# Two attention blocks on eight cores: the group statistics of images 2 to 7 by block transpositions and sums on VectorE and small operations on GpSimd, in place of TensorE's averaging products

## The chip, the cores and the metric

The kernel runs on the eight cores of one Trainium2 chip. Every core does the same work on four images of its own, and the cores exchange nothing. The metric is the device time of one execution in microseconds, that of the slowest core.

## The reference

The input x has the shape (32, 128, 32, 32): 32 images of 128 channels and 1024 positions. Two blocks follow on each other. Each normalises its input by groups of channels (32 groups of 4 channels in the first block, 8 groups of 16 in the second), forms queries, keys and values by 128x128 matrices, attends over all 1024 positions of an image, and adds the projected result to its input:

```
mean = jnp.mean(xg, axis=(2, 3, 4), keepdims=True)
var = jnp.var(xg, axis=(2, 3, 4), keepdims=True)
xn = ((xg - mean) * jax.lax.rsqrt(var + EPS)).reshape(b, c, h, w)
xn = xn * gamma[None, :, None, None] + beta[None, :, None, None]
...
q, k, v = x_r @ Wq.T + bq, x_r @ Wk.T + bk, x_r @ Wv.T + bv
attn = jax.nn.softmax(jnp.einsum('bnc,bmc->bnm', q, k) * c ** (-0.5), axis=-1)
out = jnp.einsum('bnm,bmc->bnc', attn, v)
return x + (out @ Wo.T + bo)
```

EPS is 1e-5, all arithmetic is float32.

## The kernel before

A core's work is eight passes, numbered f = 0 to 7 and called images 0 to 7 in what follows: its four images through the first block (0 to 3), then the same four through the second (4 to 7). Channels lie on the 128 partitions, the 1024 positions along the free axis. An image's attention is done in eight tiles of 128 queries. For a tile TensorE forms 128x1024 scores in one of two PSUM buffers (`ps_scores`), VectorE takes the row maxima (`maxima`, L1027), ScalarE the exponentials with their row sums (L562), VectorE the reciprocal of the sums (L1035), and the probabilities are divided on ScalarE (L569) or GpSimd (`divide`, L432). TensorE then transposes them by 128x128 blocks into `ps_trans` (L785), ScalarE writes the high part of the transposed tile (`probs_t_high`, L549), VectorE the low part (`probs_t_low`, L1043), and TensorE multiplies them with the values into `ps_out` (`split_product`, L671 to L673). Products in full precision are thus made of three products of high and low parts. After eight such products of one half of the queries VectorE adds bias and input and writes the block's result (`output`, L1057), which frees `ps_out` for the other half.

The engines run their own instruction lists, written out in order, and meet only by semaphores. All follow one pipeline. After a hand-written opening, step a (1 to 8) has eight slots. In slot s TensorE makes the scores of tile s of image a, the transpositions and products of a tile that lies six slots back, and a piece of the front of image a + 1: its statistics in slots 1 to 3, its normalisation, and from slot 5 on the projections of its queries and values (`project`, into `ps_front`). The tables `AT_END`, `BEHIND_TRANSPOSES` and `BEHIND_SCORES` say behind which work of which slot TensorE does such a piece. `ORDER`, derived from them, counts the uses of `ps_front`. In step 1 the slots begin at 3 and the statistics lie one slot later (`late`).

The statistics go as follows. In slot 1 VectorE makes the mean and the variance of each channel (`bn_stats`, L923, and `bn_aggr`, L930, in `mean_var`). TensorE multiplies the means with a 128x128 matrix of group averages (`average("mean", f)`, L685), at the end of slot 1. VectorE takes each channel's distance from its group's mean and adds its square to the channel's variance (`spreads`, L942 to L945), first thing in slot 2. TensorE averages these over the groups (`average("var", f)`, L685), behind the transpositions of slot 2. VectorE adds EPS (`variance`, L953), GpSimd raises it to the power -0.5 (`reciprocal_spread`, L426, one column), and in slot 3 VectorE forms the factor `gain` and the summand `shift` of the normalisation (`gain_and_shift`, L962 and L964), ahead of the output of the half before. ScalarE and GpSimd then write the normalised image (`hn`, L440, its high part, L518, and its low part, L458).

On GpSimd the power stands ahead of the division of tile 1, the normalisation, the low half of `hn`, the division of tile 3, the other low half and the division of tile 5.

Of the kernel before, what the change touches and what calls it, by code (L numbers as in the profile page):

```python
# [23 lines left out]
BATCH, C, SIDE = 32, 128, 32  # L24
# [8 lines left out]
STEPS = 2 * IMAGES  # L33
BN = 6
HIGH, LOW = 0, 1
LARGEST = 3.4028234663852886e38
# [11 lines left out]
def by_pool(a):  # L48
# [20 lines left out]
WARM = (9, 3, 1, 6)  # L69
BEHIND_TRANSPOSES = {}  # L70
AT_END = {}
# [17 lines left out]
for _f in range(2, STEPS):  # L89
    if _f > 2:  # L90
        AT_END[_f - 1, 1] = (_f, "mean")
    BEHIND_TRANSPOSES[_f - 1, 2 + late(_f - 1)] = (_f, "var")
    AT_END[_f - 1, 5] = (_f, "q0")
    AT_END[_f - 1, 6] = (_f, "v0")
    AT_END[_f - 1, 7] = (_f, "q1")
    AT_END[_f, 0] = (_f, "v1")
    BEHIND_SCORES[_f, 1] = (_f, "v2")


def front_order():  # L100

    order = [(0, "mean"), (0, "var")] + list(IN_OPENING)
    for a in range(1, STEPS):
        for slot in range(TILES):
            order += [at[a, slot] for at in (BEHIND_SCORES, BEHIND_TRANSPOSES, AT_END) if (a, slot) in at]
    return order
# [10 lines left out]
def two_blocks(nc, x, weights, vectors, out):  # L117
    ctx = ExitStack()
    with ctx:
# [41 lines left out]
        bn = sb("bn", [P, 2 * BN])  # L161
        mean_var = sb("mean_var", [P, 2])
        neg_mean = sb("neg_mean", [P, 1])
        mean_off = sb("mean_off", [P, 1])
# [46 lines left out]
        stats_chain = sem("stats_chain")  # L211
        rstd_ready = sem("rstd_ready")
        norm_ready = sem("norm_ready")
        row_term_ready = sem("row_term_ready")
# [9 lines left out]

        STATS, NORM = 6, 2
        SETUP_PE, SETUP_ACT, SETUP_DVE = 2, 2, 5

        def wait(eng, semaphore, value):

            if value > 0:  # L230
                eng.wait_ge(semaphore, value)

        def vector(l, name):
# [103 lines left out]
        def made_before(a, slot):  # L337

            item = AT_END.get((a, slot - 1) if slot else (a - 1, TILES - 1))
            return item if item and item[1] != "mean" else None  # L340

# [59 lines left out]
        def _(pool):  # L401
# [9 lines left out]
            for l in (0, 1):  # L411
                groups, size = GROUPS[l], C // GROUPS[l]
                av = averager[l][:, :].rearrange("p (g s) -> p g s", g=groups)

                pool.affine_select(out=av, in_=av, compare_op=ALU.is_ge, fill=0.0, base=0,
                                   pattern=[[-size, groups], [0, size]], channel_multiplier=1) \
                    .then_inc(consts_made, 1)
                pool.wait_ge(consts_made, 6 + 2 * l)
                pool.affine_select(out=av, in_=av, compare_op=ALU.is_ge, fill=0.0, base=size - 1,
                                   pattern=[[size, groups], [0, size]], channel_multiplier=-1) \  # L420
                    .then_inc(consts_made, 1)

            def reciprocal_spread(f):

                pool.wait_ge(stats_chain, STATS * (f + 1))
                pool.tensor_tensor(rstd[:, :], var_eps[:, :], minus_half[:, :], ALU.pow).then_inc(rstd_ready, 1)  # L426

            def divide(n, parity, tile):
# [54 lines left out]
            def step(a, parity, before, now, after):  # L483
                if now:
                    first_, second, third = by_pool(a)
                    if after:
                        reciprocal_spread(a + 1)
                    divide(8 * a + first_, parity, first_)
                    if after:
                        normalised(a + 1, after.source, 0)  # L490
                        normalised(a + 1, after.source, 1)
                        low_hn(a + 1, 0)
                    divide(8 * a + second, parity, second)
                    if after:
                        low_hn(a + 1, 1)
                    divide(8 * a + third, parity, third)
# [143 lines left out]
        def _(pe):  # L640
# [5 lines left out]
            def fold_scores(l):  # L646

                pe.wait_ge(score_weights_loaded[l], 16)
                if l == 1:

                    pe.wait_ge(front_emptied, use(2, "var") + 1)
                scores_, _ = setup_banks(l)
# [161 lines left out]
            def opening(zero, one, two):  # L814
# [38 lines left out]
                products(0, 0, 7)  # L853
                average("mean", 2)
                scores(10, 1, 1, 2)
# [11 lines left out]
            def step(a, parity, before, now, after):  # L867
                def make(item):
                    if item and item[1] in ("mean", "var"):
                        average(item[1], item[0])  # L870
                    elif item:
                        project(item[1], item[0])

                for slot in slots(a):
# [8 lines left out]
                    make(BEHIND_TRANSPOSES.get((a, slot)))  # L883
                    if has_products(slot, before, now):
# [10 lines left out]
        def _(dve):  # L895
# [30 lines left out]
            def statistics_together(f):  # L926

                dve.wait_ge(stats_chain, STATS * f + 2)
                dve.sem_inc(dve_passed, 1)
                dve.bn_aggr(mean_var[:, :], bn[:, :]).then_inc(stats_chain, 1)  # L930

            def statistics(f, work):

                statistics_of_half(f, work, 0)
                statistics_of_half(f, work, 1)
                statistics_together(f)

            def spreads(f):
# [18 lines left out]
            def gain_and_shift(f, block):  # L957

                if f == 0:
                    dve.wait_ge(vectors_loaded, 16)  # L960
                dve.wait_ge(rstd_ready, f + 1)
                dve.tensor_tensor(gain[:, :], rstd[:, :], vector(block, "gamma"), ALU.mult).then_inc(norm_ready, 1)  # L962
                dve.wait_ge(norm_ready, NORM * f + 1)
                dve.scalar_tensor_tensor(shift[:, :], neg_mean[:, :], gain[:, :], vector(block, "beta"),  # L964
                                         ALU.mult, ALU.add).then_inc(norm_ready, 1)
# [94 lines left out]
            def opening(zero, one, two):  # L1060
# [54 lines left out]
                low_values("v2", 1)  # L1115
                statistics_together(2)
                maxima(9, 1, 1, 1)
                low_probs_half(0, 7, one, 0)
                spreads(2)
                low_probs_half(0, 7, one, 1)  # L1120
# [11 lines left out]
            def step(a, parity, before, now, after):  # L1132
                for slot in slots(a):
                    since = slot - 1 - late(a) if after else None
                    if since == 1 and a > 1:
                        spreads(a + 1)
                    if since == 2:
# [13 lines left out]
                    if after and slot == 1:  # L1151
                        statistics(a + 1, after)
# [48 lines left out]
```

## Time and profile before

| | us |
|---|---|
| median of three runs | 282.68 (282.65 to 285.85) |
| the profiled execution | 285.02 |
| its span, first to last instruction of the slowest core | 283.2 |
| spans of the eight cores | 280.0 to 283.2 |

The profile is that of one execution, taken on the slowest of the eight cores (core 7). Its times are microseconds from the first instruction unless marked ns. Engines: PE is TensorE, PEld its loading of weights, DVE VectorE, ACT ScalarE, POOL GpSimd. A row of the timeline gives the start, the duration, the engine, the line, the operation, output<-input, the shape, the count and, in brackets, idle time before it with what ended it. The starts of TensorE's rows in the timeline are earlier than in the chain, because products overlap there and are laid end to end in the chain.

### The profile page before, as it was taken

To read this page: it belongs to the slowest core of one execution; us is meant where nothing else is said; L and a number is where in the kernel's file an instruction comes from. 1 tells how busy PE (TensorE), PEld (TensorE's weight loads), DVE (VectorE), ACT (ScalarE), POOL (GpSimd) and SP (SyncE) were. 2 spreads that over 40 slices of the span, in tenths; PEclk is the share of its full clock that TensorE was granted. 3 is DMA by queue.
4 is the path that set the end of the run, shared out by engine and by line. 5 is a ranking of instruction groups with operands and counts; after the bars stand their busy time and mean duration, and the time that the engine had idled before them with its cause. 6 is when DMAs were issued, how large, how long until landed. Compare 5 with 4: busy or idle time off the path is not lost.

```text
span 283.2 us, 4390 instructions; the slowest of 8 cores (280.0 to 283.2 us)
## 1 busy us (share of the span) xinstructions
PE 277.1 (98%) x1553; PEld 236.1 (83%) x1553; DVE 221.2 (78%) x487; ACT 210.1 (74%) x352; POOL 71.6 (25%) x82
## 2 busy tenths in 40 slices
PE   7999999999999999999999999999999999999994
PEld 7978888888888888888888888888888888888882
DVE  2799877688897779878797888977798786977662
ACT  1458766888769886788769887698867887679741
POOL 3539500640045100640036100451006400111000
PEclk9998889999999999999999999999999999999999
DMA  6700000000000000000000000001000010000100
GB/s 172 199 1 2 0 2 1 0 2 0 1 3 0 0 0 2 0 1 2 1 0 2 0 0 2 0 0 46 33 0 2 0 74 0 2 0 2 75 37 37
DMA packets 2181, 5.00 MB, mean 18 GB/s; under 512 B 368, under 2 KB 880, under 8 KB 2160
## 3 DMA queue, kind: packets, MB, share of 16 engines
q1 hardware_dynamic: 2160, 4.73, 5.3%
q8 instruction: 12, 0.20, 0.3%
q14 instruction: 9, 0.07, 0.1%
HBM read 2.63 MB, written 2.10 MB: 17 GB/s over the span
## 4 chain that ended last, share of the span: by engine, by line
PE 95%; DVE 2%; POOL 0%; issue 0%; POOLq 0%; DVEq 0%
PE ps_trans L785 19%; PE ps_out L671 11%; PE ps_out L673 11%; PE ps_out L672 10%; PE ps_scores L755 10%; PE ps_scores L756 10%; PE ps_scores L758 10%; PE ps_front L716 5%; PE ps_scores L644 2%; PE ps_scores L785 1%; PE ps_front L672 1%; PE ps_front L673 1%; PE ps_front L671 1%; PE ps_front L685 1%; PE ps_out L716 1%
## 5 line engine op out<-in xcount | busy, mean ns | idle before, releaser
L549 ACT ACTIVATE probs_t_high<-ps_trans 128x512 fp32r<-128x512 f32 x120 | 65.2, 596 | 32.0 <-PE ps_trans L785 29.5
L1027 DVE CUSTOM_DVE_ANT_0 ps_scores<-ps_scores,row_term 128x1024 f32<-128x1024 f32 x62 | 76.1, 1228 | 10.5 <-PE ps_scores L758 9.5
L1043 DVE TENSOR_TENSOR probs_t_low<-ps_trans,probs_t_high 128x512 fp32r<-128x512 f32 x120 | 77.1, 683 | 8.2 <-ACT probs_t_high L549 7.3
L562 ACT ACTIVATE probs<-ps_scores,neg_max 128x1024 f32<-128x1024 f32 x62 | 69.5, 1120 | 3.3 <-DVE neg_max L1027 3.3
L785 PE MATMUL ps_trans<-identity,probs 128*128 128x128 f32 x480 | 62.7, 274 | 0.0
L785 PEld LDWEIGHTS ps_trans<-identity,probs 128*128 128x128 f32 x480 | 56.2, 141 | 7.3 <-issue 0.2
L671 PE MATMUL ps_out<-probs_t_high,v_high 128*128 128x512 f32 x128 | 55.9, 437 | 0.0
L673 PE MATMUL ps_out<-probs_t_high,v_low 128*128 128x512 f32 x128 | 50.5, 394 | 0.0
L672 PE MATMUL ps_out<-probs_t_low,v_high 128*128 128x512 f32 x128 | 50.4, 393 | 0.0
L755 PE MATMUL ps_scores<-hn_s_high,g_high 128*128 128x512 f32 x122 | 50.3, 412 | 0.0
L756 PE MATMUL ps_scores<-hn_s_low,g_high 128*128 128x512 f32 x122 | 48.3, 396 | 0.0
L432 POOL TENSOR_SCALAR probs<-probs,inv_sum 128x1024 f32<-128x1024 f32 x28 | 31.4, 1125 | 49.5 <-DVE inv_sum L1035 49.5
L569 ACT ACTIVATE probs<-probs,inv_sum 128x1024 f32<-128x1024 f32 x36 | 41.3, 1147 | 0.5 <-DVE inv_sum L1035 0.5
L758 PE MATMUL ps_scores<-hn_s_high,g_low 128*128 128x512 f32 x122 | 38.2, 395 | 0.0
L426 POOL TENSOR_TENSOR rstd<-var_eps,minus_half 128x1 f32<-128x1 f32 x8 | 4.5, 556 | 117.5 <-DVE var_eps L953 117.5
L673 PEld LDWEIGHTS ps_out<-probs_t_high,v_low 128*128 128x128 f32 x128 | 24.1, 188 | 5.7
L758 PEld LDWEIGHTS ps_scores<-hn_s_high,g_low 128*128 128x128 f32 x122 | 23.3, 191 | 5.2
L671 PEld LDWEIGHTS ps_out<-probs_t_high,v_high 128*128 128x128 f32 x128 | 24.3, 190 | 3.7 <-DVE probs_t_low L1043 0.5
L672 PEld LDWEIGHTS ps_out<-probs_t_low,v_high 128*128 128x128 f32 x128 | 24.4, 191 | 2.9
L756 PEld LDWEIGHTS ps_scores<-hn_s_low,g_high 128*128 128x128 f32 x122 | 23.3, 191 | 4.2
L755 PEld LDWEIGHTS ps_scores<-hn_s_high,g_high 128*128 128x128 f32 x122 | 23.3, 191 | 4.1
L458 POOL TENSOR_TENSOR hn_s_low<-hn,hn_s_high 128x512 fp32r<-128x512 f32 x15 | 19.6, 1305 | 14.9 <-ACT hn_s_high L518 14.7
(133 smaller groups left out, 283.2 us busy)
## 6 DMA issues: line engine op xcount, KB each, us to landing
image<-in_x SPq DMA_DIRECT2D x3, 512.0 KB, 8.3
out<-result SPq DMA_DIRECT2D x3, 512.0 KB, 2.9
image<-in_x SPq DMA_DIRECT2D x2, 256.0 KB, 3.2
w_raw<-in_weights SPq DMA_DIRECT2D x4, 128.0 KB, 4.6
out<-result SPq DMA_DIRECT2D x2, 256.0 KB, 2.4
column<-in_vectors SPq DMA_DIRECT2D x1, 6.0 KB, 3.5
```

Of the source, the lines that this page charges most:

```text
L549: act.activation(probs_t[slot % 2][HIGH][:, part], trans_banks(slot, now)[:, part], ACT.Copy) \
L562: act.activation(probs[parity][:, tile, :], scores_banks(a, tile)[:, :], ACT.Exp, scale=-1.0, bias=neg_max[parity][:, tile:tile + 1], accu ...
L569: act.activation(probs[parity][:, tile, :], probs[parity][:, tile, :], ACT.Copy, scale=inv_sum[parity][:, tile:tile + 1]).then_inc(act_div ...
L671: pe.matmul(ps, stationary[HIGH], moving[HIGH], start=start, stop=False)
L672: pe.matmul(ps, stationary[HIGH], moving[LOW], start=False, stop=False)
L673: return pe.matmul(ps, stationary[LOW], moving[HIGH], start=False, stop=stop)
L755: pe.matmul(ps, queries[HIGH], hn_split[parity][HIGH][:, keys], start=True, stop=False)
L756: pe.matmul(ps, queries[HIGH], hn_split[parity][LOW][:, keys], start=False, stop=False)
L758: mm = pe.matmul(ps, queries[LOW], hn_split[parity][HIGH][:, keys], start=False, stop=True)
L785: mm = pe.transpose(trans_banks(slot, now)[:, at:at + P], probs[parity][:, 4 * half + j, key:key + P], identity[:, :])
L1027: dve.tensor_tensor_reduce(out=banks[:, :], in0=banks[:, :], in1=row_term[parity][:, tile:tile + 1].broadcast_to([P, N]), scale=-1.0, scal ...
L1043: dve.tensor_tensor(low_part[:, part], trans_banks(slot, now)[:, part], high_part[:, part].bitcast(F32), ALU.subtract).then_inc(trans_empt ...
```

## The change

For images 2 to 7 the two averaging products go. VectorE aggregates mean and variance into columns 0 and 32 of a zeroed 128x64 tile (`gather`) and transposes it by blocks of 32x32, so that the 32 channels of a block lie along the free axis; a sum over the channels of each group follows. GpSimd forms the mean with its sign turned, the distances, their squares and the spreads, four operations on 128x32; VectorE sums the spreads over the groups; GpSimd scales them and adds EPS, and raises them to the power -0.5 over 128x32, each group's value read once for every channel of it. A second transposition by blocks brings the factor and the mean back to one column each. Images 0 and 1 keep the old way.

```diff
-              "v0"), (1, "q0"), (1, "v1"), (1, "v2"), (2, "mean"), (1, "q1"))
+              "v0"), (1, "q0"), (1, "v1"), (1, "v2"), (1, "q1"))
...
-    if _f > 2:
-        AT_END[_f - 1, 1] = (_f, "mean")
-    BEHIND_TRANSPOSES[_f - 1, 2 + late(_f - 1)] = (_f, "var")
...
+            def group_squares(f, block):
+
+                sums, means = each_of_group(group_sum, block), by_group(gathered, 0, block)
+                pool.wait_ge(group_sums_ready, f - 1)
+                pool.tensor_scalar(by_group(gather_back, 1, block), sums, -1.0 / group_size(block), 1.0, ALU.mult,
+                                   ALU.mult).then_inc(group_chain, 1)
+                pool.wait_ge(group_chain, CHAIN * (f - 2) + 1)
+                pool.tensor_tensor(by_group(group_off, 0, block), by_group(gather_back, 1, block), means,
+                                   ALU.add).then_inc(group_chain, 1)
...
+            def group_reciprocals(f, block):
+
+                groups = BLOCK // group_size(block)
+                pool.wait_ge(group_spread_sums_ready, f - 1)
+                pool.tensor_scalar(group_var[:, 0:groups], group_spread_sum[:, 0:groups], 1.0 / group_size(block),
+                                   EPS, ALU.mult, ALU.add).then_inc(group_chain, 1)
+                pool.wait_ge(group_chain, CHAIN * (f - 2) + 4)
+                pool.tensor_tensor(by_group(gather_back, 0, block), each_of_group(group_var, block),
+                                   by_group(minus_halves, 0, block), ALU.pow).then_inc(terms_ready, 1)
...
                     if after:
-                        reciprocal_spread(a + 1)
+                        group_squares(a + 1, after.block)
+                        group_reciprocals(a + 1, after.block)
                     divide(8 * a + first_, parity, first_)
...
+            def statistics_gathered_in_rows(f):
...
+                dve.bn_aggr(gather[:, 0:2 * BLOCK:BLOCK], bn[:, :]).then_inc(stats_chain, 1)
+                dve.wait_ge(stats_chain, stats_before(f) + 3)
+                dve.transpose(gathered[:, :], gather[:, :]).then_inc(statistics_gathered, 1)
+                dve.wait_ge(statistics_gathered, f - 1)
+                block = f // IMAGES
+                dve.tensor_reduce(out=group_sum[:, 0:BLOCK // group_size(block)], in_=by_group(gathered, 0, block),
+                                  op=ALU.add, axis=mybir.AxisListType.X).then_inc(group_sums_ready, 1)
...
             def gain_and_shift(f, block):
...
+                if f < 2:
+                    dve.wait_ge(rstd_ready, f + 1)
+                else:
+                    dve.wait_ge(terms_ready, f - 1)
+                    dve.transpose(scattered[:, :], gather_back[:, :]).then_inc(terms_scattered, 1)
+                    dve.wait_ge(terms_scattered, f - 1)
+                    inverse, mean = scattered[:, 0:1], scattered[:, BLOCK:BLOCK + 1]
...
-                    if since == 1 and a > 1:
-                        spreads(a + 1)
+                    if since == 1:
+                        spread_sums(a + 1)
...
-                    if since == 1:
-                        variance(a + 1)
```

Where the instructions stand now is shown at three places of step a = 4, which prepares image 5. VectorE around the end of slot 1 and the start of slot 2, before:

```order
L930 BN_AGGR mean_var<-bn 128x2 [waits stats_chain]
L990 TENSOR_SCALAR row_term<-ps_front,r_bias 128x2 [waits front_high]
L999 TENSOR_TENSOR v_low<-ps_front,v_high 128x256 [waits front_high]
L1027 ISA ps_scores,neg_max<-ps_scores,row_term 128x1024 [waits row_term_ready,scores_ready]
L1027 ISA neg_max 128x1
L1043 TENSOR_TENSOR probs_t_low<-ps_trans,probs_t_high 128x512 [waits trans_high] x2
L942 TENSOR_TENSOR mean_off<-mean_var,ps_front 128x1 [waits front_filled]
L943 TENSOR_SCALAR neg_mean<-ps_front 128x1
L945 SCALAR_TENSOR_TENSOR spread<-mean_off,mean_var 128x1 [waits stats_chain]
L1035 RECIPROCAL inv_sum<-row_sum 128x1 [waits exp_done]
```

and after:

```order
L1007 BN_AGGR gather<-bn 128x2 [waits stats_chain]
L1009 STREAM_TRANSPOSE gathered<-gather 128x64 [waits stats_chain]
L1012 TENSOR_REDUCE group_sum<-gathered 128x2 [waits statistics_gathered]
L1081 TENSOR_SCALAR row_term<-ps_front,r_bias 128x2 [waits front_high]
L1090 TENSOR_TENSOR v_low<-ps_front,v_high 128x256 [waits front_high]
L1118 ISA ps_scores,neg_max<-ps_scores,row_term 128x1024 [waits row_term_ready,scores_ready]
L1118 ISA neg_max 128x1
L1134 TENSOR_TENSOR probs_t_low<-ps_trans,probs_t_high 128x512 [waits trans_high] x2
L1019 TENSOR_REDUCE group_spread_sum<-group_spread 128x2 [waits group_spreads_ready]
L1126 RECIPROCAL inv_sum<-row_sum 128x1 [waits exp_done]
```

The transposition and the sum over the groups stand directly behind the aggregation, ahead of the row terms, the maxima and the low parts of the tile; the three operations of `spreads` have become one sum.

VectorE from slot 2's maxima to the output of slot 3 (`between`), before:

```order
L1027 ISA ps_scores,neg_max<-ps_scores,row_term 128x1024 [waits row_term_ready,scores_ready]
L1027 ISA neg_max 128x1
L953 TENSOR_SCALAR var_eps<-ps_front 128x1 [waits front_filled,front_emptied]
L1043 TENSOR_TENSOR probs_t_low<-ps_trans,probs_t_high 128x512 [waits stats_chain,trans_high]
L1043 TENSOR_TENSOR probs_t_low<-ps_trans,probs_t_high 128x512 [waits trans_high]
L962 TENSOR_TENSOR gain<-rstd,column 128x1 [waits rstd_ready]
L964 SCALAR_TENSOR_TENSOR shift<-neg_mean,gain,column 128x1 [waits norm_ready]
L1035 RECIPROCAL inv_sum<-row_sum 128x1 [waits exp_done]
L1057 SCALAR_TENSOR_TENSOR between<-ps_out,b_out,image 128x512 [waits pv_done]
```

and after:

```order
L1118 ISA ps_scores,neg_max<-ps_scores,row_term 128x1024 [waits row_term_ready,scores_ready]
L1118 ISA neg_max 128x1
L1134 TENSOR_TENSOR probs_t_low<-ps_trans,probs_t_high 128x512 [waits trans_high] x2
L1050 STREAM_TRANSPOSE scattered<-gather_back 128x64 [waits terms_ready]
L1053 TENSOR_TENSOR gain<-scattered,column 128x1 [waits terms_scattered]
L1055 SCALAR_TENSOR_TENSOR shift<-scattered,gain,column 128x1 [waits norm_ready]
L1126 RECIPROCAL inv_sum<-row_sum 128x1 [waits exp_done]
L1148 SCALAR_TENSOR_TENSOR between<-ps_out,b_out,image 128x512 [waits pv_done]
```

`variance` is gone from between the maxima and the low parts; the second transposition, which waits for GpSimd's terms, stands ahead of `gain`, and with it ahead of the output.

GpSimd in the same step, from the statistics to the first low half of `hn`, before:

```order
L426 TENSOR_TENSOR rstd<-var_eps,minus_half 128x1 [waits stats_chain]
L432 TENSOR_SCALAR probs<-probs,inv_sum 128x1024 [waits inv_sum_ready]
L440 TENSOR_SCALAR hn<-between,gain,shift 128x512 [waits norm_ready] x2
L458 TENSOR_TENSOR hn_s_low<-hn,hn_s_high 128x512 [waits hn_high_ready,hn_ready]
L432 TENSOR_SCALAR probs<-probs,inv_sum 128x1024 [waits inv_sum_ready]
L458 TENSOR_TENSOR hn_s_low<-hn,hn_s_high 128x512 [waits hn_high_ready,hn_ready]
```

and after:

```order
L473 TENSOR_SCALAR gather_back<-group_sum 128x32 [waits group_sums_ready]
L476 TENSOR_TENSOR group_off<-gather_back,gathered 128x32 [waits group_chain]
L479 TENSOR_TENSOR group_square<-group_off 128x32 [waits group_chain]
L482 TENSOR_TENSOR group_spread<-group_square,gathered 128x32 [waits group_chain]
L489 TENSOR_SCALAR group_var<-group_spread_sum 128x2 [waits group_spread_sums_ready]
L492 TENSOR_TENSOR gather_back<-group_var,minus_halves 128x32 [waits group_chain]
L499 TENSOR_SCALAR probs<-probs,inv_sum 128x1024 [waits inv_sum_ready]
L507 TENSOR_SCALAR hn<-between,gain,shift 128x512 [waits norm_ready] x2
L525 TENSOR_TENSOR hn_s_low<-hn,hn_s_high 128x512 [waits hn_high_ready,hn_ready]
```

In place of one power of one column stand five small operations and a power of 32 columns, in a chain, ahead of the same division.

## Rows read from the trace of the kernel before

**Rows 1.** The page, headline and part 1: busy us, share, instructions.
```profile
PE 277.1 (98%) x1553; PEld 236.1 (83%) x1553; DVE 221.2 (78%) x487; ACT 210.1 (74%) x352; POOL 71.6 (25%) x82
```

**Rows 2.** The page, part 4: the chain that ended last, by engine.
```profile
PE 95%; DVE 2%; POOL 0%; issue 0%; POOLq 0%; DVEq 0%
```

**Rows 3.** The chain in order of time, 137 to 156 us: start, us, what.
```profile
140.76 0.87 PE ps_trans L785 x8
...
144.64 0.87 PE ps_trans L785 x8
...
148.50 0.87 PE ps_trans L785 x8
...
152.16 0.87 PE ps_trans L785 x8
...
149.13 0.48 PE L671 MATMUL ps_out<-probs_t_high,v_high 128*128 128x512 f32 x1
```

**Rows 4.** Timeline of VectorE, image 5: start, us, operation, idle before.
```profile
141.27 0.21 DVE L930 BATCH_NORM_AGGREGATE mean_var<-bn 128x2 f32<-128x12 f32 x1
...
144.15 0.15 DVE L942 TENSOR_TENSOR mean_off<-mean_var,ps_front 128x1 f32<-128x1 f32 x1
...
144.47 0.16 DVE L1035 RECIPROCAL inv_sum<-row_sum 128x1 f32<-128x1 f32 x1
...
145.83 0.15 DVE L953 TENSOR_SCALAR var_eps<-ps_front 128x1 f32<-128x1 f32 x1
146.14 1.29 DVE L1043 TENSOR_TENSOR probs_t_low<-ps_trans,probs_t_high 128x512 fp32r<-128x512 f32 x2 [0.16 <-DVE var_eps L953]
147.34 0.41 DVE L962 TENSOR_TENSOR gain<-rstd,column 128x1 f32<-128x1 f32 x1
147.79 0.22 DVE L964 SCALAR_TENSOR_TENSOR shift<-neg_mean,gain,column 128x1 f32<-128x1 f32 x1
...
148.00 0.73 DVE L1057 SCALAR_TENSOR_TENSOR between<-ps_out,b_out,image 128x512 f32<-128x512 f32 x1
```

**Rows 5.** Timelines of VectorE and TensorE in the tail.
```profile
271.73 0.75 DVE L1057 SCALAR_TENSOR_TENSOR result<-ps_out,b_out,between 128x512 f32<-128x512 f32 x1 [0.35 <-PE ps_out L673]
...
272.53 0.50 PE L671 MATMUL ps_out<-probs_t_high,v_high 128*128 128x512 f32 x1
```

**Rows 6.** VectorE's group of 128x128 by line: xcount, busy us, mean ns, idle.
```profile
L901 DVE SCALAR_TENSOR_TENSOR g_t_low<-ps_front,g_t_high 128x128 fp32r<-128x128 f32 x1 | 0.3, 292 | 1.6 <-ACT ext_t L513 1.6
```

**Rows 7.** GpSimd's groups by line and form: xcount, busy us, mean ns, idle.
```profile
L432 POOL TENSOR_SCALAR probs<-probs,inv_sum 128x1024 f32<-128x1024 f32 x28 | 31.3, 1122 | 49.6 <-DVE inv_sum L1035 49.6
L458 POOL TENSOR_TENSOR hn_s_low<-hn,hn_s_high 128x512 fp32r<-128x512 f32 x15 | 19.6, 1305 | 14.9 <-ACT hn_s_high L518 14.7
L440 POOL TENSOR_SCALAR hn<-between,gain,shift 128x512 f32<-128x512 f32 x8 | 6.1, 763 | 1.5 <-DVE shift L964 1.5
...
L426 POOL TENSOR_TENSOR rstd<-var_eps,minus_half 128x1 f32<-128x1 f32 x8 | 4.4, 554 | 117.6 <-DVE var_eps L953 117.6
...
L403 POOL MEMSET minus_half<- 128x1 f32 x1 | 0.1, 98 | 0.3 <-POOLq L1179 0.3
```

**Rows 8.** Timeline of GpSimd, image 5.
```profile
146.08 0.55 POOL L426 TENSOR_TENSOR rstd<-var_eps,minus_half 128x1 f32<-128x1 f32 x1 [19.04 <-DVE var_eps L953]
146.62 1.13 POOL L432 TENSOR_SCALAR probs<-probs,inv_sum 128x1024 f32<-128x1024 f32 x1
```

**Rows 9.** The tile gain, all eight images: ns min/median/max.
```profile
L962 DVE TENSOR_TENSOR gain<-rstd,column x8: 156/400/407, 9.1 to 213.4; 128x1 f32<-128x1 f32 x8
```

**Rows 10.** Timelines of VectorE and TensorE, step a = 1.
```profile
46.62 0.21 DVE L1035 RECIPROCAL inv_sum<-row_sum 128x1 f32<-128x1 f32 x2
...
50.63 0.40 DVE L962 TENSOR_TENSOR gain<-rstd,column 128x1 f32<-128x1 f32 x1
...
52.98 1.28 DVE L1043 TENSOR_TENSOR probs_t_low<-ps_trans,probs_t_high 128x512 fp32r<-128x512 f32 x2
...
56.62 1.03 PE L785 MATMUL ps_trans<-identity,probs 128*128 128x128 f32 x8
```

More of the change, by code:

```diff
@@ L34 @@
 BN = 6
+BLOCK = 32
 HIGH, LOW = 0, 1
@@ L104, in front_order @@
         for slot in range(TILES):
-            order += [at[a, slot] for at in (BEHIND_SCORES, BEHIND_TRANSPOSES, AT_END) if (a, slot) in at]
+            order += [at[a, slot] for at in (BEHIND_SCORES, AT_END) if (a, slot) in at]
     return order
@@ L162, in two_blocks @@
         mean_var = sb("mean_var", [P, 2])
+        gather = sb("gather", [P, 2 * BLOCK])
+        gathered = sb("gathered", [P, 2 * BLOCK])
+        gather_back = sb("gather_back", [P, 2 * BLOCK])
+        scattered = sb("scattered", [P, 2 * BLOCK])
+        group_sum = sb("group_sum", [P, BLOCK])
+        group_off = sb("group_off", [P, BLOCK])
+        group_square = sb("group_square", [P, BLOCK])
+        group_spread = sb("group_spread", [P, BLOCK])
+        group_spread_sum = sb("group_spread_sum", [P, BLOCK])
+        group_var = sb("group_var", [P, BLOCK])
+        minus_halves = sb("minus_halves", [P, BLOCK])
         neg_mean = sb("neg_mean", [P, 1])
@@ L231, in wait, with stats_before, group_size, by_group @@
                 eng.wait_ge(semaphore, value)
+        def stats_before(f):
+            return STATS * min(f, 2) + 3 * max(f - 2, 0)
+        def group_size(block):
+            return C // GROUPS[block]
+        def by_group(buffer, at, block):
+            return buffer[:, at * BLOCK:(at + 1) * BLOCK].rearrange("p (g s) -> p g s", s=group_size(block))
+        def each_of_group(buffer, block):
+            size = group_size(block)
+            return buffer[:, 0:BLOCK // size].rearrange("p (g s) -> p g s", s=1).broadcast_to([P, BLOCK // size, size])
         def vector(l, name):
@@ L339, in made_before @@
             item = AT_END.get((a, slot - 1) if slot else (a - 1, TILES - 1))
-            return item if item and item[1] != "mean" else None
+            return item
         def setup_banks(l):
@@ L421, in _ @@
                     .then_inc(consts_made, 1)
+            pool.memset(gather[:, :], 0.0).then_inc(consts_made, 1)
+            pool.memset(minus_halves[:, :], -0.5).then_inc(consts_made, 1)
+            pool.wait_ge(consts_made, CONSTS + 2)
             def reciprocal_spread(f):
@@ L868, in make @@
                 def make(item):
-                    if item and item[1] in ("mean", "var"):
-                        average(item[1], item[0])
-                    elif item:
+                    if item:
                         project(item[1], item[0])
@@ L936, in statistics, with spread_sums @@
                 statistics_together(f)
+            def statistics_gathered_in_rows(f):
+                if f == 2:
+                    dve.wait_ge(consts_made, CONSTS + 2)
+                dve.wait_ge(stats_chain, stats_before(f) + 2)
+                dve.bn_aggr(gather[:, 0:2 * BLOCK:BLOCK], bn[:, :]).then_inc(stats_chain, 1)
[5 more added lines that the diff above has]
+                                  op=ALU.add, axis=mybir.AxisListType.X).then_inc(group_sums_ready, 1)
+            def spread_sums(f):
+                block = f // IMAGES
+                dve.wait_ge(group_spreads_ready, f - 1)
+                dve.tensor_reduce(out=group_spread_sum[:, 0:BLOCK // group_size(block)],
+                                  in_=by_group(group_spread, 0, block), op=ALU.add, axis=mybir.AxisListType.X)                     .then_inc(group_spread_sums_ready, 1)
             def spreads(f):
@@ L957, in gain_and_shift @@
             def gain_and_shift(f, block):
+                inverse, mean = rstd[:, :], neg_mean[:, :]
                 if f == 0:
                     dve.wait_ge(vectors_loaded, 16)
-                dve.wait_ge(rstd_ready, f + 1)
-                dve.tensor_tensor(gain[:, :], rstd[:, :], vector(block, "gamma"), ALU.mult).then_inc(norm_ready, 1)
+                if f < 2:
[5 more added lines that the diff above has]
+                    inverse, mean = scattered[:, 0:1], scattered[:, BLOCK:BLOCK + 1]
+                dve.tensor_tensor(gain[:, :], inverse, vector(block, "gamma"), ALU.mult).then_inc(norm_ready, 1)
                 dve.wait_ge(norm_ready, NORM * f + 1)
-                dve.scalar_tensor_tensor(shift[:, :], neg_mean[:, :], gain[:, :], vector(block, "beta"),
+                dve.scalar_tensor_tensor(shift[:, :], mean, gain[:, :], vector(block, "beta"),
                                          ALU.mult, ALU.add).then_inc(norm_ready, 1)
@@ L1151, in step @@
                     if after and slot == 1:
-                        statistics(a + 1, after)
+                        statistics_of_half(a + 1, after, 0)
+                        statistics_of_half(a + 1, after, 1)
+                        statistics_gathered_in_rows(a + 1)
                     if (a, slot) in BEHIND_SCORES:
```

24 lines of the change are left out of this document (17 added, 7 removed).

## The prediction

> **What bounds the kernel now.** I read the page's engine totals first, then the chain of waits by engine, then the same chain in order of time over three tiles of one image, and last the timelines of VectorE and GpSimd beside it. TensorE is busy 277.1 of 283.2 us, VectorE 221.2, GpSimd 71.6 [rows 1], and the chain that ended last is TensorE for 95% [rows 2]. In the middle of an image (image 5, whose statistics are made at step a = 4) the chain has no gap at all: from one tile's transpositions to the next are 3.88, 3.86 and 3.66 us [rows 3]. So any work that leaves TensorE shortens the kernel, if nothing else becomes late. The question is how near the other engines are to being late, and VectorE is near in this very stretch: from the aggregation at 141.27 to the output at 148.00 its rows follow on each other with one idle 0.16 us (those that matter stand in [rows 4]). That output releases ps_out for the products that TensorE begins at 149.13 [rows 3, 4]; it ends at 148.73. Where TensorE does wait for such an output, in the tail, it starts 0.05 us after it (271.73 + 0.75, then 272.53) [rows 5]. VectorE therefore has 149.13 - 148.73 - 0.05 = 0.35 us to spare there, and no more.
>
> **What leaves TensorE.** Twelve averaging products (two for each of images 2 to 7). Of the three tiles above, the two that hold one of them each (image 5's means at the end of slot 1, its spreads in slot 2) are 3.88 and 3.86 us long, the third, which holds none, 3.66 [rows 3]: 0.22 and 0.20 us for one, what it adds to the product behind it included; I take 0.22. 12 x 0.22 = 2.6 us is all that the change can give back, 0.9% of the time.
>
> **What VectorE loses and gains.** Out go the two groups of small rows: mean_off to the next reciprocal, 144.15 to 144.47, so 0.32 us, and var_eps with the wait behind it, 145.83 to 146.14, so 0.31 us [rows 4]. In come four instructions an image. The two transpositions of 128x64 and the two sums of 128x32 have no row in this trace; below them stand 128x1 operations (0.15 us), above them a 128x128 one (0.29 us) [rows 4, 6]. I take 0.22 and 0.18, being between in columns, and 0.04 for VectorE waiting on itself (gain ends 147.75, shift starts 147.79 [rows 4]). Behind the aggregation this is 0.04 + 0.22 + 0.04 + 0.18, about 0.5 us, in front of row_term, maxima and the low parts of tile 1. Tile 2 then loses 0.32 and gains 0.13 to 0.18, and var_eps is gone: VectorE is level again at the end of tile 2. The low parts of tile 1, which TensorE's next transpositions wait for, end as mean_off starts, at 144.15, and would come at about 144.7; the transpositions' second half wants them near 144.85 (144.64, less 0.22 saved, and half of 0.87 on [rows 3]): that still fits. With the bounds instead, 0.15 or 0.29 for each of the four, the end of tile 2 moves by 0.2 us either way, which is inside the 0.35 only just.
>
> **What GpSimd gets.** Instead of one power of 128x1, five small operations and a power of 128x32, in a chain. For a small operation the nearest rows are a memset of 128x1 at 0.10 us and a TENSOR_SCALAR, 0.763 us for 512 columns and 1.122 for 1024 [rows 7]: 0.70 ns a column and 0.40 us that don't depend on the size. I take 0.40. The first four run from 142.06 (the sums at 141.96, and 0.10 us from VectorE to GpSimd, as var_eps's end at 145.98 to rstd's start at 146.08 [rows 4, 8]) to about 143.8. VectorE asks for them at 144.65, so they are hidden with 0.9 us to spare. At 1 us each they would come about 1.5 us late, which is the other end of that cost.
>
> The second pair is not hidden: the sum of spreads ends at 144.83, the scaling runs from 144.93 to 145.33, the power starts at 145.37. All hangs on how long a power takes for 32 columns; the trace has it only for one column, 554 ns in the mean of eight [rows 7]. Below, a column costs no more than in the two-input row (1305 ns for 512, 2.55 ns each): 554 ns + 31 x 2.55 ns = 0.63 us. Above, only a memset's 0.098 us is fixed and 456 ns come again for each column: 0.098 + 32 x 0.456 = 14.7 us. Between these far ends I go by the row of the power itself and the 0.40 us found for TENSOR_SCALAR: 554 - 404 = 150 ns a column, 0.404 + 32 x 0.150 = 5.2 us. A power is much arithmetic per column, and 128x1 is already one column on every partition, so nothing in these rows says that further columns ride along for nothing.
>
> One thing more hangs behind the power. GpSimd's next instruction is a division that is ready, and gain takes 400 ns in the middle of the eight against 156 in the opening [rows 9]. At image 5 it starts at 147.34 and ends at 147.75, and the division runs from 146.62 to 147.75 [rows 4, 8]: gain ends with the division. (The Trainium skill, page "SBUF — State Buffer", section "SBUF: two separate sides", says that an operation of VectorE with two SBUF inputs and one of GpSimd exclude each other for their whole length, whichever starts first; the trace agrees, 0.41 us instead of 0.16. By that rule gain cannot end before the division behind the power does.) So gain ends 1.13 us after a long power.
>
> **The sum.** With 5.2 us the power ends at 150.57, and VectorE, through with tile 2 at about 147.4, waits 3.2 us for it; the division runs to 151.70, gain ends there, and the output ends 0.98 us later as before (147.75 to 148.73), at 152.68. TensorE starts its products at 152.73 in place of 149.13: +3.6 us, in which the 0.44 us saved is already spent. That is so in five steps, a = 2 to 6: +18.0 us. Step a = 1 asks for gain one tile later: the sum of spreads stands ahead of the reciprocals of 46.62 and ends near 46.8, the power would start at 47.3 and end at 52.5, gain at 53.7 in place of 51.03; the low parts of that tile move from 52.98 to 55.6, and TensorE's transpositions start at 56.62 [rows 10]. The fold of the second block's weights lies between and hides nearly all of it: -0.4 + 0.3, about -0.1 us. The total is +17.9 us. The profiled execution took 285.02 us with a span of 283.2, and the median of the runs is 282.68; the difference added to the median gives 300.6 us. Nothing else becomes late: the division of tile 3 and the low halves of hn wait for shift and move with it, but what needs them, the projections at the end of slot 5 and the transpositions of slot 6, stands behind the delayed products on TensorE and moves as far.
>
> **Rivals.**
> The power is short (not slower). Price by the lower bound, 0.63 us: it ends at 146.0, the division is over at 147.1 before VectorE asks, gain takes 0.16 instead of 0.41 and the transposition's 0.26 takes that place. The output stays at 148.73, TensorE starts at 148.78: -0.35 in five steps, -0.44 in the first, -2.2 us, so 280.5. It decides where the power is below 1.6 us (gain then ends at 148.10, which costs exactly what was saved); up to 2.8 us the time stays within 2%. For it speaks that 128x1 may be nearly all fixed cost; against it, that a memset of 128x1 takes 98 ns and the power 554. The Trainium skill, page "GPSIMD Engine Reference", section "Performance versus the Vector engine", gives 2.6 cycles per element for an operation with two inputs at 1.2 GHz: by that alone, as an estimate, 32 columns are 0.07 us more than one, and this rival would be the forecast; the 1305 ns row agrees for a subtraction, and no run here shows it for a power.
> The power is longer yet. At 14.7 us each of the six steps has some 9.5 more: 17.9 + 57, so 357. For it speaks that GpSimd's small rows are near 0.1 us, so that nearly all of 554 would be the power; against it the 0.40 us found in the larger rows. At 8.5 us it would be 320, at 11 us 336 (six times 3.3 or 5.8 more).
> VectorE is the bound with a short power: each of its four new instructions at 0.29 and GpSimd's at 0.55, the 0.35 us are gone and the time is 282 to 284, no change.
>
> **How the numbers follow.** A power of 2.8 to 8.5 us, the forecast: 0.40, with 288 to 320 as its own range. Above 8.5 us: 0.18. Below 2.8 us, by the first or third rival: 0.39. Faster by over 2% needs 5.7 us where 2.6 are to be had: 0.03, kept for a tail or a clock that I don't see. About 2% is what a measurement of this kernel can tell from no change. So faster 0.03, same 0.39, slower 0.58. The range reaches from the short power, 280.3, to a power of about 11 us, 336; some 0.13 is left out, nearly all above.
>
> **What would show it.** In the profile after: L685 only in images 0 and 1; the transpositions of tiles 1 to 3 evenly about 3.65 us apart where no wait is; the power on 128x32 as a row of its own in GpSimd's groups (5 us, or 0.6); VectorE's second transposition with idle time before it, released by the power; TensorE's products of tile 3 with idle time before them, released by the output; gain ending with the division. The prediction is wrong if the power's row is below 2 us, and wrong in mechanism if it is long and VectorE doesn't wait for it, or if TensorE waits in tile 1 or 2 instead.

## The result, and the profile after

The changed kernel takes 310.75 us in the median of its runs where the kernel before takes 282.66: a ratio of 1.096, with a 95% interval of 1.087 to 1.104. That is 28.1 us more. The forecast was 300.6, so 17.9 more. Some executions are slow, with a lower granted clock on some of the cores (324.71 us here, 359.38 with the power twice), and the ratios here and below are taken over the fast ones; since those of the kernel before gather near 282.6 and near 285.5 us, 1.096 is not the quotient of the two medians.

The page of the profile after, its engine totals (busy us, share of the span, instructions), its row of granted clocks and the chain that ended last:

```profile
PE 283.8 (92%) x1529; PEld 237.7 (77%) x1529; DVE 225.3 (73%) x487; ACT 211.9 (69%) x352; POOL 108.0 (35%) x114
...
PEclk9999999999879999799998999869999799999999
...
PE 71%; DVE 14%; POOL 11%; ACT 2%; issue 1%; POOLq 0%; DVEq 0%; ACTq 0%
```

TensorE issues 24 instructions fewer (two for each of the twelve averaging products), but its share of the chain has gone from 95% [rows 2] to 71%. GpSimd, which had no share, now has 11%, all of it the power. The clock row has dips in the middle of the run, one for each of steps 2 to 6.

GpSimd's groups by line and form (count, busy us, mean ns, idle before):

```profile
L492 POOL TENSOR_TENSOR gather_back<-group_var,minus_halves 128x32 f32<-128x32 f32 x6 | 32.6, 5434 | 0.5
...
L476 POOL TENSOR_TENSOR group_off<-gather_back,gathered 128x32 f32<-128x32 f32 x6 | 1.5, 254 | 0.5
...
L467 POOL TENSOR_TENSOR rstd<-var_eps,minus_half 128x1 f32<-128x1 f32 x2 | 1.1, 572 | 8.8 <-DVE var_eps L1037 8.8
```

The power of 128x32 takes 5.43 us, an addition of the same shape 0.25. The group of the power of one column beside it is that of [rows 7].

Step a = 4, which prepares image 5 as in [rows 4, 8]. VectorE's timeline:

```profile
154.88 1.28 DVE L1134 TENSOR_TENSOR probs_t_low<-ps_trans,probs_t_high 128x512 fp32r<-128x512 f32 x2
159.41 0.25 DVE L1050 STREAM_TRANSPOSE scattered<-gather_back 128x64 f32<-128x64 f32 x1 [3.25 <-POOL gather_back L492]
159.69 0.91 DVE L1053 TENSOR_TENSOR gain<-scattered,column 128x1 f32<-128x1 f32 x1
...
160.85 0.73 DVE L1148 SCALAR_TENSOR_TENSOR between<-ps_out,b_out,image 128x512 f32<-128x512 f32 x1
```

GpSimd's:

```profile
153.95 5.43 POOL L492 TENSOR_TENSOR gather_back<-group_var,minus_halves 128x32 f32<-128x32 f32 x1
159.48 1.12 POOL L499 TENSOR_SCALAR probs<-probs,inv_sum 128x1024 f32<-128x1024 f32 x1
```

and TensorE's:

```profile
156.80 1.03 PE L853 MATMUL ps_trans<-identity,probs 128*128 128x128 f32 x8
161.64 0.80 PE L739 MATMUL ps_out<-probs_t_high,v_high 128*128 128x512 f32 x1 [3.80 <-DVE between L1148]
162.23 0.63 PE L740 MATMUL ps_out<-probs_t_low,v_high 128*128 128x512 f32 x1
162.66 0.63 PE L741 MATMUL ps_out<-probs_t_high,v_low 128*128 128x512 f32 x1
```

The reader is to see one chain in them. VectorE is through with tile 2 at 156.2 and waits 3.25 us for the power. The division follows the power at once, from 159.48 to 160.60, and gain, which has nothing else to wait for, ends with it. The output ends at 161.58, and TensorE starts at 161.64 after a wait of 3.80 us. The same wait stands in each of steps 2 to 6 (3.7 to 3.8 us).

The first product then takes 0.80 us and those behind it 0.63, and from the second on each starts 0.43 us after the last, where products are 0.23 apart in the kernel before. TensorE's stretches of one microsecond there (length, busy us and count, granted clock, DMA share, GB/s):

```profile
157.00:158.00 1.00, 0.84 (x8) 1.00 0.00 0
158.00:159.00 1.00, 0.00 (x0) 1.00 0.00 0
...
162.00:163.00 1.00, 1.00 (x3) 0.50 0.00 0
163.00:164.00 1.00, 1.00 (x4) 0.50 0.00 0
164.00:165.00 1.00, 1.00 (x5) 0.68 0.00 0
165.00:166.00 1.00, 1.00 (x7) 1.00 0.06 16
```

Behind the wait TensorE works at half of its clock, 1.2 GHz in place of 2.4. At this step that lasts until about 164.6. In steps 2, 4 and 5 the clock falls during the wait, in steps 3 and 6 only 0.3 and 0.6 us after work has begun again. In the five steps TensorE works at 0.50 for about 5.3, 3.4, 3.0, 5.9 and 3.4 us, 21.0 us in all. A product that starts 0.43 us after the last in place of 0.23 loses 0.20 of 0.43 us, so an estimate from these spacings is 9.8 us lost. The forecast had no term for it.

### The profile page after: what moved, and what is told of

It reads as the page before. It is cut to its first block, busy times and chain, and to the rows that moved or that the text cites. A ratio compares the mean times of both kernels' runs of the same rounds, so it can differ in the third digit from the quotient of the medians.

```text
span 308.8 us, 4346 instructions; the slowest of 8 cores (307.0 to 308.8 us)
## 1 busy us (share of the span) xinstructions
PE 283.8 (92%) x1529; PEld 237.7 (77%) x1529; DVE 225.3 (73%) x487; ACT 211.9 (69%) x352; POOL 108.0 (35%) x114
## 4 chain that ended last, share of the span: by engine, by line
PE 71%; DVE 14%; POOL 11%; ACT 2%; issue 1%; POOLq 0%; DVEq 0%; ACTq 0%
PE ps_trans L853 12%; POOL gather_back L492 11%; PE ps_out L739 9%; PE ps_out L741 8%; PE ps_out L740 8%; PE ps_scores L823 7%; PE ps_scores L824 7%; PE ps_scores L826 7%; PE ps_front L784 3%; PE ps_scores L712 2%; DVE probs_t_low L1134 2%; DVE ps_scores L1118 2%; DVE bn L987 2%; DVE gain L1053 2%; DVE v_low L1090 1%
## 5 line engine op out<-in xcount | busy, mean ns | idle before, releaser
L739 PE MATMUL ps_out<-probs_t_high,v_high 128*128 128x512 f32 x128 | 58.0, 453 | 18.9 <-DVE between L1148 11.3
L741 PE MATMUL ps_out<-probs_t_high,v_low 128*128 128x512 f32 x128 | 52.7, 412 | 0.0
L740 PE MATMUL ps_out<-probs_t_low,v_high 128*128 128x512 f32 x128 | 52.3, 409 | 0.0
L823 PE MATMUL ps_scores<-hn_s_high,g_high 128*128 128x512 f32 x122 | 51.2, 420 | 0.0
L824 PE MATMUL ps_scores<-hn_s_low,g_high 128*128 128x512 f32 x122 | 49.5, 406 | 0.0
L492 POOL TENSOR_TENSOR gather_back<-group_var,minus_halves 128x32 f32<-128x32 f32 x6 | 32.6, 5434 | 0.5
L741 PEld LDWEIGHTS ps_out<-probs_t_high,v_low 128*128 128x128 f32 x128 | 25.3, 198 | 6.1
L823 PEld LDWEIGHTS ps_scores<-hn_s_high,g_high 128*128 128x128 f32 x122 | 24.2, 199 | 4.9
L740 PEld LDWEIGHTS ps_out<-probs_t_low,v_high 128*128 128x128 f32 x128 | 25.4, 199 | 3.2
L473 POOL TENSOR_SCALAR gather_back<-group_sum 128x32 f32<-128x32 f32 x6 | 1.3, 216 | 72.9 <-DVE group_sum L1012 72.9
```

The costliest lines, as they stand in the source:

```text
L492: pool.tensor_tensor(by_group(gather_back, 0, block), each_of_group(group_var, block), by_group(minus_halves, 0, block), ALU.pow).then_inc ...
L739: pe.matmul(ps, stationary[HIGH], moving[HIGH], start=start, stop=False)
L740: pe.matmul(ps, stationary[HIGH], moving[LOW], start=False, stop=False)
L741: return pe.matmul(ps, stationary[LOW], moving[HIGH], start=False, stop=stop)
L823: pe.matmul(ps, queries[HIGH], hn_split[parity][HIGH][:, keys], start=True, stop=False)
L824: pe.matmul(ps, queries[HIGH], hn_split[parity][LOW][:, keys], start=False, stop=False)
```

## The experiments

What there is to tell apart: whether the power alone holds the time or the rest of the change as well; what the excess of 10 us over the forecast is; and whether gain is long because of the division. All edits are to the changed kernel.

**A multiplication in place of the power.** The factor of the normalisation is then not the reference's.

```diff
-                                   by_group(minus_halves, 0, block), ALU.pow).then_inc(terms_ready, 1)
+                                   by_group(minus_halves, 0, block), ALU.mult).then_inc(terms_ready, 1)
```

> The power over 128x32 is replaced by a multiplication of the same shape, so the factor of the normalisation is not what the reference computes. Theory (the power alone holds the time: VectorE waits for it, TensorE waits for VectorE's output, and the granted clock falls after each such wait): the multiplication takes about 0.25 us, as the other operations of 128x32 in the profile after (0.24 to 0.25), no wait is left, the granted clock stays at 1.00 after step 2, and the time is 280 to 281.5 us, below the kernel before by what the averaging products cost. Rival (VectorE is the bound in slots 1 to 3 by its added transpositions and sums, whatever the power takes): TensorE still waits for the output in slot 3, 0.3 us or more in each of five steps, and the time is 282.5 to 284.

Measured: 280.4 us, 0.988 of the kernel before (0.982 to 0.994). The chain in order of time around slots 1 to 3 of step 4 (start, us, what):

```profile
137.12 0.87 PE ps_trans L853 x8
...
140.76 0.98 PE ps_trans L853 x8
...
144.52 0.87 PE ps_trans L853 x8
...
148.15 0.87 PE ps_trans L853 x8
```

The tiles are 3.64, 3.76 and 3.63 us apart, where [rows 3] have 3.88, 3.86 and 3.66. The first products of tiles 2 and 3 of step 4 start at 141.50 and 145.15, 3.65 us apart; in the changed kernel they start at 153.95 and 161.64, so one wait delays TensorE by 4.04 us (4.0 in each of the five steps). So all that the change costs hangs on the power; without it the change returns 2.3 us against the median of 282.66. Only the 0.98 in place of 0.87 is left of the third rival: in slot 2 TensorE waits about 0.1 us in the middle of the transpositions.

**The power over the groups alone.**

```diff
-                pool.tensor_tensor(by_group(gather_back, 0, block), each_of_group(group_var, block),
-                                   by_group(minus_halves, 0, block), ALU.pow).then_inc(terms_ready, 1)
+                pool.tensor_tensor(group_rstd[:, 0:groups], group_var[:, 0:groups], minus_halves[:, 0:groups],
+                                   ALU.pow).then_inc(group_chain, 1)
+                pool.wait_ge(group_chain, CHAIN * (f - 2) + 5)
+                pool.tensor_scalar(by_group(gather_back, 0, block), each_of_group(group_rstd, block), 1.0, 1.0, ALU.mult,
+                                   ALU.mult).then_inc(terms_ready, 1)
```

> The power is taken over the groups alone (8 columns for images 2 and 3, 2 for the others) and a multiplication by 1 on GpSimd spreads it to 32 columns. Theory (the power costs by the column): on the line through 554 ns for one column and 5.43 us for 32, 157 ns a column, 8 columns take 1.65 us and 2 columns 0.71; with 0.25 for the spreading the factor is there before VectorE asks for it, and the time is 280 to 282 us. Rival (what costs is reading each group's value several times, or a fixed part of a power of several columns): the power still takes over 4 us or the spreading takes it over, and the time is over 300.

Measured: 281.2 us, 0.990 (0.986 to 0.994). GpSimd's groups:

```profile
L493 POOL TENSOR_TENSOR group_rstd<-group_var,minus_halves 128x8 f32<-128x8 f32 x2 | 3.3, 1660 | 0.2
L493 POOL TENSOR_TENSOR group_rstd<-group_var,minus_halves 128x2 f32<-128x2 f32 x4 | 2.8, 711 | 0.3
...
L496 POOL TENSOR_SCALAR gather_back<-group_rstd 128x32 f32<-128x32 f32 x6 | 1.3, 218 | 0.5
```

One, two, eight and 32 columns take 554, 711, 1660 and 5434 ns. They lie on one line, 397 ns and 157.4 ns a column, within 5 ns. This power costs by the column, and reading a group's value several times costs nothing of note: the spreading, which reads the same way, takes 0.22 us.

**Products that fill TensorE's wait.** Nobody reads what they write.

```diff
+                    if after and a > 1 and slot == 3:
+                        pe.wait_ge(front_emptied, use(a, "v2") + 1)
+                        for _ in range(14):
+                            pe.matmul(ps_front[:, 0:P], identity[:, :], identity[:, :], start=True, stop=True)
                     if has_products(slot, before, now):
                         products(a, parity, slot)
```

> The changed kernel with 14 products of the identity with itself (two instructions each, about 0.22 us) into the idle ps_front, ahead of TensorE's products of slot 3 in steps 2 to 6, where it waits 3.8 us; nobody reads them. Theory (the six products after a wait take 2.9 us in place of 1.4 because the clock was granted at half after the wait): TensorE's wait falls to about 0.7 us, the clock stays at 1.00, the output comes at the same time as before, and five times 1.5 us go: 302 to 304 us. Rival (those products are slow for another reason, such as what else runs then): they stay slow, and the time is 310 to 311.

Measured: 301.2 us, 1.065 of the kernel before (1.056 to 1.073), 9.6 us less than the changed kernel. TensorE's timeline at step 4:

```profile
153.78 3.29 PE L951 MATMUL ps_front<-identity 128*128 128x128 f32 x28
157.73 0.50 PE L739 MATMUL ps_out<-probs_t_high,v_high 128*128 128x512 f32 x1 [0.65 <-DVE between L1152]
158.07 0.39 PE L740 MATMUL ps_out<-probs_t_low,v_high 128*128 128x512 f32 x1
158.30 0.39 PE L741 MATMUL ps_out<-probs_t_high,v_low 128*128 128x512 f32 x1
```

and its stretches from step 4 on:

```profile
140.00:180.00 40.00, 39.31 (x232) 1.00 0.00 1
180.00:220.00 40.00, 39.28 (x232) 1.00 0.04 14
220.00:260.00 40.00, 39.31 (x229) 1.00 0.04 14
```

The power still takes 5.43 us and VectorE still waits 3.3 us for it; TensorE is merely not idle, and its clock stays at 1.00. All but 0.6 us of the excess over the forecast goes. By the starts of the products in the two profiles, the changed kernel falls behind this one by 2.5, 1.6, 1.4, 2.7 and 1.5 us behind its five waits, 9.6 in sum. That is more than the 7.5 us expected, which took the 1.5 us of six slow products as the loss of every step; in steps 2 and 5 the slow stretch reached far into the scores and the next transpositions.

**The first division behind the normalisations.**

```diff
-                    divide(8 * a + first_, parity, first_)
+                    if not after:
+                        divide(8 * a + first_, parity, first_)
                     if after:
                         normalised(a + 1, after.source, 0)
                         normalised(a + 1, after.source, 1)
+                        divide(8 * a + first_, parity, first_)
```

> The changed kernel with GpSimd's first division put behind the two normalisations, so that nothing runs on GpSimd between the power and shift. Theory (gain takes 0.9 us because the division behind the power holds it off): gain takes 0.16 us, VectorE's output comes 0.7 us earlier in five steps, TensorE's wait is 3.1 us in place of 3.8, and the time is 306 to 308 us. Rival (gain is long for another reason, its input coming from the transposition before it): gain stays at 0.9 us and the time at 310 to 311.

Measured: 305.7 us, 1.077 (1.069 to 1.085), 5.0 less than the changed kernel. VectorE's timeline at step 4:

```profile
157.98 0.25 DVE L1052 STREAM_TRANSPOSE scattered<-gather_back 128x64 f32<-128x64 f32 x1 [3.24 <-POOL gather_back L492]
158.26 0.16 DVE L1055 TENSOR_TENSOR gain<-scattered,column 128x1 f32<-128x1 f32 x1
```

Gain takes 0.16 us with nothing running on GpSimd, and TensorE's waits fall from 3.8 to 3.0 or 3.1 us. Five times 0.75 us are 3.7 of the 5.0. Of the rest, some 0.4 us lie in step 1 by the starts of its products. TensorE works at half clock for 19.8 us in place of 21.0, some 0.6 us by the estimate above. No run separates these two parts.

**Gain one slot later, with the long power kept.**

```diff
-                    if since == 2:
+                    if since == (2 if a == 1 else 3):
                         gain_and_shift(a + 1, after.block)
...
-                    if after and slot == 3 + late(a):
+                    if after and slot == 4:
```

> The changed kernel with the power of 128x32 kept, and gain and shift asked for one slot later in steps 2 to 6 (slot 4, behind the output of slot 3), ScalarE's normalisation one slot later too. Theory (the power costs time only because VectorE stands waiting for it ahead of the output): the power of 5.4 us ends while VectorE does the work of slot 3, TensorE doesn't wait, the clock stays at 1.00, and the time is 280 to 282 us. Rival (a long power on GpSimd costs wherever it stands, by holding VectorE off or by what stands behind it on GpSimd, the divisions and the low halves of hn): 290 us or more.

Measured: 281.0 us, 0.992 (0.989 to 0.996). In the timelines of GpSimd and VectorE the power runs from 146.55 to 151.98. VectorE comes to ask for it only then, and TensorE waits for no output:

```profile
146.55 5.43 POOL L492 TENSOR_TENSOR gather_back<-group_var,minus_halves 128x32 f32<-128x32 f32 x1
...
148.98 0.73 DVE L1148 SCALAR_TENSOR_TENSOR between<-ps_out,b_out,image 128x512 f32<-128x512 f32 x1
...
152.02 0.24 DVE L1050 STREAM_TRANSPOSE scattered<-gather_back 128x64 f32<-128x64 f32 x1
152.29 0.92 DVE L1053 TENSOR_TENSOR gain<-scattered,column 128x1 f32<-128x1 f32 x1
```

A power of 5.4 us costs nothing where nobody stands waiting for it. Gain is still held off by the division (0.92), and that costs nothing either, as no output stands behind it in slot 4.

**The power twice.**

```diff
+                pool.tensor_tensor(by_group(group_scratch, 0, block), each_of_group(group_var, block),
+                                   by_group(minus_halves, 0, block), ALU.pow)
                 pool.tensor_tensor(by_group(gather_back, 0, block), each_of_group(group_var, block),
                                    by_group(minus_halves, 0, block), ALU.pow).then_inc(terms_ready, 1)
```

> The changed kernel with the power of 128x32 done twice, the first time into a tile that nobody reads. Theory: the wait of TensorE grows by the whole second power in each of five steps, 3.8 to about 9.2 us, and step 1, where 5.4 us were nearly hidden, waits for most of it; the stretch at half clock behind a wait stays about as long as it was, 3 us, so the time grows by 5 x 5.4 + 4 to 5.4 = 31 to 33 us, to 341 to 344 us. Rival (the clock's loss grows with the wait): the products behind each wait stay slow for longer, and the time is above 350.

Measured: 346.25 us in the profiled execution alone, so without an interval; that is between the two. TensorE's waits (who waited for whom, us in total, times, longest):

```profile
PE ps_out L742 <- DVE between L1151: 27.4, 3, 9.2
PE ps_out L742 <- DVE result L1151: 18.3, 2, 9.2
PE ps_trans L856 <- DVE probs_t_low L1137: 4.7, 1, 4.7
```

The wait of steps 2 to 6 grew from 3.8 to 9.2 us, by the second power and no more, and step 1 now waits 4.7 us, in its transpositions as the prediction had placed it. The waits are 50.4 us in sum where the changed kernel has 18.9: 31.5 of the 35.5 us between the two profiled executions (346.25 and 310.73). TensorE's work at half clock behind the waits of steps 2 to 6 lasts 5.0 to 5.2 us, within the 3.0 to 5.9 of the shorter waits, and step 1 has one of its own, of about 6 us until 64 us, that the changed kernel lacks. In sum that is 31.1 us in place of 21.0, some 4.7 us lost by the estimate above, where 4 are left to explain. So the clock's loss doesn't grow as the wait does: the wait of steps 2 to 6 is 2.4 times as long, the work at half clock behind it 5.0 us in the mean in place of 4.2.

**Both cures of the power's place.** The power over the groups alone, and the division behind the normalisations; the edits are those above.

> The power over the groups alone with the spreading behind it, and the first division behind the two normalisations. Theory: with a power of 0.7 to 1.7 us the division held gain off only for images 2 and 3; the time is that of the version with the power over the groups, less 0 to 0.7 us: 280.3 to 281.2. Rival (the division comes too late for the transpositions of slot 6 when it stands behind the normalisations): 282 or more.

Measured: 280.6 us, 0.991 (0.986 to 0.995). Gain takes 159 ns in the mean of its six. It is, with the power over the groups alone and with gain one slot later, one of three versions that are shorter than the kernel before by 0.8 to 1.0%. The interval of each lies below 1, but the gain is less than the 2% that the prediction names as the least to be told from no change, and the runs don't tell the three apart.

## Why the prediction was right, and the term that it lacked

What leaves TensorE was sized rightly: 2.6 us at most, and 2.3 came back where the power was taken out. The rival of a short power was priced at 280.5 and the multiplication gave 280.4.

The power over 32 columns was taken at 5.2 us and is 5.43. The choice between 0.63 and 14.7 us went by the fixed part of another operation, 0.40 us, and it is luck that the power's own fixed part is the same, 0.397. The runs show the line; that the fixed part of TENSOR_SCALAR should be that of a power was only argued, and the small operations of 128x32, taken at 0.40 too, are 0.19 to 0.25. By the page "GPSIMD Engine Reference" of the Trainium skill, section "Performance versus the Vector engine", 2.6 cycles an element at 1.2 GHz would, as an estimate, have made the power 0.6 us. Between the addition of 128x32 at 0.25 us and the subtraction of 128x512 at 1.31 [rows 7] a column costs 2.2 ns, which fits that figure; the power at 157 ns a column does not, and the measurement decides.

The chain behind the power came as written: VectorE's wait 3.25 us (forecast 3.2), gain ending with the division, TensorE's products 4.04 us late (3.6 and the 0.44 saved), no wait of TensorE on the output in step 1. That the sizes meet so closely is luck in part: the power was 0.2 us longer than forecast, and started 0.2 us earlier, because the scaling ahead of it took 0.19 us in place of 0.40. The range's upper end is off by a little: a power of 11 us gives 335 by the prediction's own terms, not 336. The lock named there from the Trainium skill, page "SBUF — State Buffer", section "SBUF: two separate sides", is borne out by the version that moves the division: 0.91 us with it, 0.16 without.

The step that failed is the sum. It took TensorE's time behind a wait to be what it was before, so that a wait of 3.6 us would cost 3.6. In its place the granted clock fell to 0.50 in three of the five waits and within 0.6 us behind the other two, and TensorE then worked at that clock for 3.0 to 5.9 us. With the clock held, in the filled version, 9.6 us go, and the time is 301.2 us, 0.6 from the forecast. The mechanism was right and the size was short by this term: 28.1 us in place of 17.9. The Trainium skill, page "TensorE: Matmul & The Clock Gate", section "Part 1: The HAM clock gate (the "warmup" mystery)", says that the array's clock is halved when TensorE has been idle and is given back once it has been busy again. The trace agrees (1.00, then 0.50, then 1.00), and so does the filled version. One fall on record is not of that kind: the last section shows a lower clock with TensorE busy throughout. The prediction named a clock only as a chance on the faster side; it should have been a term on the slower.

## What to carry to other kernels

An operation that the profile shows on one column has not been priced for many: look for a second size, and where there is none, price a power on GpSimd by the column. Take such a power over one column for each group and spread the result behind it, or ask for the result a slot later; either made this change a gain of about 1%. And where a change makes TensorE wait that never waited, price the wait twice: its own length, and the work behind it at half clock.

## What the runs showed of the hardware

The granted clock of the profiled execution of the kernel before was 0.81 from 21 to 39 us on its core, with TensorE busy in all of that stretch:

```profile
0.00:21.00 21.00, 18.89 (x109) 17.22 (x110) 13.44 (x43) 8.04 (x15) 8.95 (x21) 1.00 0.45 126
21.00:39.00 18.00, 18.00 (x88) 15.59 (x87) 16.02 (x40) 14.25 (x26) 11.40 (x11) 0.81 0.00 0
```

In the profile after, the clock is 1.00 from 15 to 45 us. So that execution of the kernel before, 285.02 us where the median is 282.68, carries a loss that the one after does not, and differences between the two profiles are some 2 us smaller than those between the medians (310.73 - 285.02 = 25.7 against 28.1). What lowers the clock under full work was not looked into.

A wait of the same length, 3.7 to 3.8 us, was followed by 3.0 to 5.9 us of work at half clock within one execution, and one of 9.2 us by 5.0 to 5.2; a wait of 0.65 us, with products of no use ahead of it, by none.
